# A patch stage with its inner weights four times on the partitions, one token bank and a new order of loads

## The diff under test

The patches and the hidden weights are stored four times on the 128 partitions, and hidden product m uses rows 32m to 32m+31 and a PSUM bank of its own. The residual product takes all 128 rows, with the residual weights in the first 32, the two biases in rows 96 and 97, where the patches hold ones, and zeros elsewhere. There is one token buffer instead of two. The first unit's patches are loaded first, and TensorE starts after three loads; the first weight matrix is loaded after the output weights have landed. VectorE rounds the first matrix ahead of all copies and the other two in halves after the first four copies. The transposes and spectrum products stand after a unit's tokens, the last ones after unit 7.

```diff
     nc, h, d, ident = core.nc, core.h, core.dram, core.ident
     hid_w, M = d["tok_wh"].shape[1], d["tok_wh"].shape[1] // P
-    rows, mrows = d["tok_wr"].shape[0], d["tok_wh"].shape[0]
+    ROWS = P // M
...
     with Layer(core, "tok") as L:
-        patch = L.sb("patch", [rows, TOK])
-        wh = L.sb("wh", [mrows, hid_w])
+        patch = L.sb("patch", [P, TOK])
+        wh = L.sb("wh", [P, hid_w])
         bh = L.sb("bh", [P, M])
         wo = L.sb("wo", [P, M, C])
-        wr = L.sb("wr", [rows, C])
+        wr = L.sb("wr", [P, C])
...
-        hid_ps = [L.ps(f"hid_ps{s}", [P, BANK]) for s in range(3)]
-        y_ps = [L.ps(f"y_ps{s}", [TT, UT // 2, BANK]) for s in range(2)]
+        hid_ps = [L.ps(f"hid_ps{m}", [P, BANK]) for m in range(M)]
+        y_ps = L.ps("y_ps", [TT, UT // 2, BANK])
...
-        loaded, ks_loaded, f_loaded, stored = (L.sem(n) for n in ("loaded", "ks_loaded", "f_loaded", "stored"))
+        loaded, out_loaded, ks_loaded, f_loaded, stored = (L.sem(n) for n in ("loaded", "out_loaded", "ks_loaded", "f_loaded", "stored"))
+        patch_loaded = [L.sem(f"patch_loaded{u}") for u in range(2)]
         w_loaded = [L.sem(f"w_loaded{n}") for n in range(3)]
...
-        PIECES = {1: (("turn", 0), ("turn", 1)), 2: (("turn", 2), ("turn", 3)), 3: (("turn", 4), ("turn", 5)),
-                  4: (("turn", 6), ("turn", 7)), 5: (("turn", 8), ("K", 0)), 6: (("spec", 0), ("spec", 1))}
+        PIECES = {1: (("turn", 0), ("turn", 1)), 2: (("turn", 2),), 3: (("turn", 3), ("turn", 4)), 4: (("turn", 5),),
+                  5: (("turn", 6), ("turn", 7)), 6: (("turn", 8), ("K", 0)), 7: (("spec", 0), ("spec", 1))}
         with nc.Block() as block:
 
             @block.sync
             def _(sp):
-                for dst, name in ((patch, "tok_x"), (wh, "tok_wh"), (bh, "tok_bh"), (wo, "tok_wo"), (wr, "tok_wr")):
+                sp.dma_start(patch[:, 0:UNIT], d["tok_x"][:, 0:UNIT]).then_inc(loaded, 16)
+                for dst, name in ((wh, "tok_wh"), (bh, "tok_bh")):
                     sp.dma_start(dst[:], d[name]).then_inc(loaded, 16)
-                for n, name in enumerate(jobs):
-                    sp.dma_start(w[n][:], d[name]).then_inc(w_loaded[n], 16)
+                for dst, name in ((wo, "tok_wo"), (wr, "tok_wr")):
+                    sp.dma_start(dst[:], d[name]).then_inc(out_loaded, 16)
+                sp.dma_start(patch[:, UNIT:2 * UNIT], d["tok_x"][:, UNIT:2 * UNIT]).then_inc(patch_loaded[0], 16)
+                sp.wait_ge(out_loaded, 32)
+                sp.dma_start(w[0][:], d[jobs[0]]).then_inc(w_loaded[0], 16)
+                sp.dma_start(patch[:, 2 * UNIT:], d["tok_x"][:, 2 * UNIT:]).then_inc(patch_loaded[1], 16)
+                for n in (1, 2):
+                    sp.dma_start(w[n][:], d[jobs[n]]).then_inc(w_loaded[n], 16)
...
             def _(pe):
                 def hidden(u):
 
+                    if u == 0:
+                        pe.wait_ge(loaded, 16 * 3)
+                    elif u <= 2:
+                        pe.wait_ge(patch_loaded[u - 1], 16)
                     for m in range(M):
-                        n = u * M + m
-                        if n >= 3:
-                            pe.wait_ge(hid_done, n - 2)
-                        nc.tensor.matmul(hid_ps[n % 3][:, 0:UNIT], wh[:, m * P:(m + 1) * P], patch[0:mrows, u * UNIT:(u + 1) * UNIT],
+                        if u >= 1:
+                            pe.wait_ge(hid_done, (u - 1) * M + m + 1)
+                        rows = slice(ROWS * m, ROWS * m + ROWS)
+                        nc.tensor.matmul(hid_ps[m][:, 0:UNIT], wh[rows, m * P:(m + 1) * P], patch[rows, u * UNIT:(u + 1) * UNIT],
                                          start=True, stop=True).then_inc(hid_ready, 1)
 
                 def tokens(u):
 
                     pe.wait_ge(hid_done, (u + 1) * M)
-                    if u >= 2:
-                        pe.wait_ge(y_free, u - 1)
+                    if u == 0:
+                        pe.wait_ge(out_loaded, 32)
+                    else:
+                        pe.wait_ge(y_free, u)
                     for t in range(UT):
-                        y = y_ps[u % 2][:, t // 2, (t % 2) * C:(t % 2 + 1) * C]
+                        y = y_ps[:, t // 2, (t % 2) * C:(t % 2 + 1) * C]
...
-                pe.wait_ge(loaded, 16 * 5)
                 hidden(0)
                 for u in range(NU):
                     if u + 1 < NU:
                         hidden(u + 1)
-                    for kind, g in PIECES.get(u, ())[:1]:
-                        prepare(kind, g)
                     tokens(u)
-                    for kind, g in PIECES.get(u, ())[1:]:
+                    for kind, g in PIECES.get(u, ()):
                         prepare(kind, g)
 
...
                         if u >= 2 and m == 0:
                             act.nop(nofuse=True)
                             act.wait_ge(y_ready, u - 1)
-                        nc.scalar.activation(hid[:, u % 2, m, :], hid_ps[n % 3][:, 0:UNIT], ACT.Silu,
+                        nc.scalar.activation(hid[:, u % 2, m, :], hid_ps[m][:, 0:UNIT], ACT.Silu,
...
-                act.wait_ge(loaded, 16 * 5)
+                act.wait_ge(loaded, 16 * 3)
...
-                    if u == 1:
+                    if u == 3:
...
-                    if u == 3:
+                    if u == 4:
...
                     dve.wait_ge(y_ready, u + 1)
-                    V.tensor_copy(h[:, u * UT:(u + 1) * UT, :], y_ps[u % 2][:].rearrange("p a (b c) -> p (a b) c", c=C)).then_inc(y_free, 1)
+                    V.tensor_copy(h[:, u * UT:(u + 1) * UT, :], y_ps[:].rearrange("p a (b c) -> p (a b) c", c=C)).then_inc(y_free, 1)
...
-                def weights(n):
+                def weights(n, part):
 
                     all_w = w[n][:]
                     blocks = all_w.rearrange("p t (n b) -> p (t n) b", b=BLOCK)
                     wide = [P, NB, BLOCK]
-                    dve.wait_ge(w_loaded[n], 16)
-                    st.then(V.reduce_max(wstep[:, n, :], blocks, AX.X, apply_absolute_value=True))
-                    st.then(V.tensor_scalar(wstep[:, n, :], wstep[:, n, :], 1.0 / W_QMAX, 1e-12, ALU.mult, ALU.max))
-                    st.then(V.reciprocal(inverse[:, n, :], wstep[:, n, :]))
-                    st.then(V.tensor_tensor(blocks, blocks, inverse[:, n, :].unsqueeze(2).broadcast_to(wide), ALU.mult))
-                    st.then(V.tensor_scalar(all_w, all_w, ROUND, ROUND, ALU.add, ALU.subtract))
-                    st.then(V.tensor_scalar(all_w, all_w, W_QMAX, -W_QMAX - 1.0, ALU.min, ALU.max))
-                    V.tensor_tensor(blocks, blocks, wstep[:, n, :].unsqueeze(2).broadcast_to(wide), ALU.mult).then_inc(w_ready, 1)
+                    if part == 0:
+                        dve.wait_ge(w_loaded[n], 16)
+                        st.then(V.reduce_max(wstep[:, n, :], blocks, AX.X, apply_absolute_value=True))
+                        st.then(V.tensor_scalar(wstep[:, n, :], wstep[:, n, :], 1.0 / W_QMAX, 1e-12, ALU.mult, ALU.max))
+                        st.then(V.reciprocal(inverse[:, n, :], wstep[:, n, :]))
+                        st.then(V.tensor_tensor(blocks, blocks, inverse[:, n, :].unsqueeze(2).broadcast_to(wide), ALU.mult))
+                    else:
+                        st.then(V.tensor_scalar(all_w, all_w, ROUND, ROUND, ALU.add, ALU.subtract))
+                        st.then(V.tensor_scalar(all_w, all_w, W_QMAX, -W_QMAX - 1.0, ALU.min, ALU.max))
+                        V.tensor_tensor(blocks, blocks, wstep[:, n, :].unsqueeze(2).broadcast_to(wide), ALU.mult).then_inc(w_ready, 1)
 
...
+                weights(0, 0)
+                weights(0, 1)
                 for u in range(NU):
-                    if u < 3:
-                        weights(u)
                     tokens(u)
-                    if u == 2:
+                    if u < 4:
+                        weights(1 + u // 2, u % 2)
+                    if u == 4:
                         dve.wait_ge(ks_loaded, 16 * 4)
                         angles()
-                    if u == 3:
+                    if u == 5:
                         terms()
-                    if u == 5:
+                    if u == 6:
                         dve.wait_ge(k_ready, 1)
                         V.tensor_copy(K[:], K_ps).then_inc(k_out, 1)
-                    if u == 6:
+                    if u == 7:
                         spectrum()
 
 
 
...
-    d["tok_x"] = np.concatenate([a["x"].reshape(-1, patch).T, np.ones((patch + 2, TOK), np.float32)])
-    d["tok_wh"] = a["L0_tok_W_h"].T
+    lanes = np.concatenate([a["x"].reshape(-1, patch).T, np.ones((patch, TOK), np.float32)])
+    copies = P // len(lanes)
+    d["tok_x"] = np.concatenate([lanes] * copies)
+    d["tok_wh"] = np.concatenate([a["L0_tok_W_h"].T] * copies)
     d["tok_bh"] = columns(a["L0_tok_b_h"])
     d["tok_wo"] = cm(a["L0_tok_W_o"].T)
```

(4 more changed lines are left out.)

## The program it belongs to

```python
xp = x.reshape(B, -1, 16)
x_cat = jnp.concatenate([xp, mask.reshape(B, -1, 16)], axis=-1)          # 32 features per token
hid = jax.nn.silu(jnp.einsum('bnf,if->bni', x_cat, W_h) + b_h)           # 512 inner features
out = jnp.einsum('bni,hi->bnh', hid, W_o) + b_o                          # 256 channels
h = out + jnp.einsum('bnf,hf->bnh', x_cat, W_r) + b_r

def lpbq_dequant(w):                                                     # the quantised layer's weights
    wb = w.reshape(O, I // 32, 32)
    s = jnp.maximum(jnp.max(jnp.abs(wb), axis=-1, keepdims=True) / 7, 1e-12)
    return (jnp.clip(jnp.round(wb / s), -8, 7) * s).reshape(O, I)
```

## The kernel as it stood

| | before |
|---|---|
| median of the timed runs | 3644.7 us |
| the profiled execution's own time | 3653.84 us |
| its span | 3652.1 us |
| TensorE busy in the span | 3019.9 us (83%) |
| VectorE busy | 1786.6 us (49%) |
| ScalarE busy | 1348.6 us (37%) |
| mean granted clock of TensorE | 0.908 |
| last token copy of the patch stage starts | 183.52 us |

### Profiler output for the unedited kernel

The page is one execution under the profiler, slowest core; times in us unless marked ns, Lnnn a source line. Parts: engine busy times, 40 slices in busy tenths (PEclk is TensorE's granted clock), DMA queues, the critical chain, the costliest instruction groups (busy, mean ns, idle before and its releaser), DMA issues. The chain is left out here.

```text
span 3652.1 us, 59885 instructions
## 1 busy us (share of the span) xinstructions
PE 3019.9 (83%) x20288; PEld 2134.3 (58%) x20289; DVE 1786.6 (49%) x3046; ACT 1348.6 (37%) x2240; POOL 901.2 (25%) x969
## 2 busy tenths in 40 slices
PE   7979565589898868788788887899997854899997
PEld 4556354366666633347555654566665323799996
DVE  3244433478888755873455555244446645111111
ACT  1145223244454435752343333333333010334342
POOL 0010145456566500000222211200000440233332
PEclk9889778689999969999899998999998877899999
DMA  1000144100000000000000000000000012666666
GB/s 56 26 6 0 57 139 144 38 2 2 2 2 2 2 26 0 0 0 15 1 0 0 0 0 12 6 9 9 11 9 21 5 62 86 219 185 177 183 180 155
DMA packets 67710, 168.75 MB, mean 46 GB/s; under 512 B 11107, under 2 KB 42454, under 8 KB 57243
## 3 DMA queue, kind: packets, MB, share of 16 engines
q1 hardware_dynamic: 50301, 138.16, 11.3%
q0 software_dynamic: 17280, 28.85, 4.2%
HBM read 137.02 MB, written 34.06 MB: 47 GB/s over the span
## 5 line engine op out<-in xcount | busy, mean ns | idle before, releaser
L830 DVE SCALAR_TENSOR_TENSOR h<-f2ex_y_ps,f_sel,h 125x256 f32 x512 | 212.3, 477 | 278.7 <-PE f2ex_y_ps L788 277.9
L1355 PE MATMUL f3ex_hid_ps<-f3ex_xT,f3ex_w_now 128*128 128x128 f32 x2240 | 266.8, 278 | 17.6 <-DMA f3ex_w<-in_f_w_dram 16.9
L1355 PEld LDWEIGHTS f3ex_hid_ps<-f3ex_xT,f3ex_w_now 128*128 128x128 f32 x2240 | 266.3, 195 | 21.7 <-issue 18.2
L1367 PE MATMUL f3ex_y_ps<-f3ex_w,f3ex_hidT 128*128 x1120 | 253.2, 379 | 0.0
L776 PE MATMUL f2ex_hid_ps<-f_xT,f2ex_w 128*128 x512 | 227.1, 587 | 8.7 <-DMA f2ex_w<-in_f_w_dram 8.7
L788 PE MATMUL f2ex_y_ps<-f2ex_w,f2ex_hid 128*125 128x256 f32 x1024 | 231.5, 379 | 0.0
L788 PEld LDWEIGHTS f2ex_y_ps<-f2ex_w,f2ex_hid 128*125 128x125 f32 x1024 | 192.0, 187 | 54.9 <-ACT f2ex_hid L813 29.2
L1367 PEld LDWEIGHTS f3ex_y_ps<-f3ex_w,f3ex_hidT 128*128 128x128 f32 x1120 | 207.5, 190 | 25.3
L1439 ACT ACTIVATE f3ex_hidT<-f3ex_hid_ps,f_b 128x128 f32<-128x128 f32 x560 | 155.9, 375 | 173.2 <-PE f3ex_hid_ps L1355 172.8
L3328 DVE COPY_PREDICATED m_a<-m_inside,m_a_ps 128x1024 f32<-128x1024 int32 x128 | 193.8, 1578 | 38.7 <-PE m_a_ps L3107 38.6
L1333 POOL DMA_INDIRECT f_y_rows<-f3ex_y,f_target x70 | 111.0, 1586 | 332.1 <-DVE f3ex_y L1414 329.1
(11 more groups left out here) (594 smaller groups left out, 6397.1 us busy)
## 6 DMA issues: line engine op xcount, KB each, us to landing
f3ex_w_now<-in_f_w_dram SPq DMA_DIRECT2D x70, 1024.0 KB
f0ex_w_now<-in_f_w_dram SPq DMA_DIRECT2D x40, 256.0 KB, 3.3
f3ex_w<-in_f_w_dram SPq DMA_DIRECT2D x1, 8192.0 KB, 28.6
f2ex_w<-in_f_w_dram SPq DMA_DIRECT2D x32, 128.0 KB, 2.1
f_x_rows<-f0p_keep SPq DMA_DIRECT2D x1, 4000.0 KB
m1ln_got<-f_y_rows SPq DMA_DIRECT2D x8, 500.0 KB
f_y_rows<-h SPq DMA_DIRECT2D x1, 4000.0 KB
f_x_rows<-f3p_keep SPq DMA_DIRECT2D x1, 4000.0 KB
```

Source lines behind the costliest of these rows:

```text
L830: ins = nc.vector.scalar_tensor_tensor(out=mine, in0=y, scalar=weight, in1=mine, op0=ALU.mult, op1=ALU.add)
L1355: ins = nc.tensor.matmul(hid_ps[at % 2][m // PER][:, m % PER, :], w1_now[:, at % W1_DEEP, k * F + m * P:k * F + (m + 1) * P], xT[:, at % 2 ...
L1367: ins = nc.tensor.matmul(y_ps[s][:], hidT[:, s, m, :], w2_sb[:, ds(e, 1), m * C:(m + 1) * C].rearrange("p a f -> p (a f)"), start=(m == 0) ...
```

## Expected

TensorE was taken to pace the patch stage: start, units, hidden products, transposes and waits end near 122 us, plus 14 of tail near 136 instead of 186; less 7 for clock falls, 43 us gained: 3601 us, range 3586 to 3622.

## Measured

Faster: a run takes 1.7% less time than it did.

The kernel takes 3584.5 us (3577.9 to 3588.9), against 3644.1 us for the kernel before beside it: 59.6 us less, a ratio of 0.9834 with a 95% interval from 0.9818 to 0.9849. The profiled execution took 3588.9 us with a span of 3587.2 us. That of the kernel before took 3653.84 us, above its timed runs (3642.0 to 3646.55), so its trace may show some microseconds more than its usual run.

What follows compares the result with a forecast made beforehand.

Steps and rivals of the forecast that it cites:

- Seven units of 10.3 us: Patch stage, TensorE: token products of seven units at full speed, 10.3 us each, counted from about 31 us on.
- The hidden products at 1.2 us a unit: Patch stage, TensorE: hidden products in four overlapping row groups take about 1.2 us a unit, against 6.85 at half speed.
- The clock: Patch stage: low-row products or waits drop it to 0.52, costing some 28 us with the slow start; denser work avoids most.
- 7 us taken off for the rest: Patch stage: allowance of 7 us for clock falls that remain, leaving 43 us gained.
- The start near 10 us: Patch stage: TensorE starts near 10 us instead of 23.2, awaiting only unit 0's patches, hidden weights and bias, roughly half a megabyte.
- second-unit token products near 31 us: Patch stage: they begin near 31 us, after a slow first unit and VectorE's first weight work ahead of the first copy.
- The tail of 14 us: End of patch stage: two spectrum products of 3.48 us each come last, with copies and stores behind them, 14 us.
- The way in which the change could have lost: Patch stage: one-bank waits for VectorE's copy every unit hold the clock at 0.52; end 205 us, 3664 us; slower given 0.03.
- the forecast end: End of the patch stage, forecast near 136 us instead of 186, before 7 us were taken off for remaining clock falls.

## Afterwards

### Why the prediction was right in its direction and too small

Forecast were 43 us less, 3601 us; measured were 59.6 us less, 3584.5 us, and in the traces 62.95 at the start of the next layer's work (VectorE's first operation there, from 190.51 to 127.56 us). **The main cause of the measured outcome is the rows that TensorE's products use in the patch stage.** With the hidden products put back on one row group and the residual product on 34 rows, and all else of the change kept, the stage ended 46.3 us later and the kernel took 3628.2 us, only 21.7 us less than the kernel before beside it. It works in two ways. Four hidden products in four row groups (sets of 32 rows) overlap, and the clock hardly falls: with them on one group alone the stage ended 28.5 us later, with 23.9 us at half clock instead of 3.4. And a residual product with as many rows as its neighbours spares TensorE a stop: on 34 rows alone it cost 9.4 us. The other 16.6 us are an earlier start and a shorter stretch up to the last token copy, less a longer tail behind it; of these only the order of the loads was put back alone, which moved the stage's end by 3.5 us and the timed runs by nothing clear of noise. What a single token buffer and the new places of the transposes are worth was not measured by itself.

Point by point:

- **"Seven units of 10.3 us" is the step that failed.** The forecast added up seven units of token products at 10.3 us each. It took the token products of the kernel before as they were, and put the effect of the wider residual product at nothing, without a reason. The rows before showed 0.33 us idle ahead of the weight load at every change between 34 and 128 rows. With 128 rows throughout they are gone: a tile takes 2.16 us instead of 2.54, a unit 8.6 instead of 10.3, some 12 us over seven units.
- The hidden products at 1.2 us a unit, from the overlap of the recurrent stage's 32-row products: right, 1.12 us measured.
- The clock: that most falls would go was right, but 7 us taken off for the rest was too much; 3.4 us at half clock cost 1.7. The reason given, denser work, is only part of it: with the hidden products on one row group TensorE was busy throughout the falls.
- The start near 10 us and second-unit token products near 31 us: they were at 6.4 and 26.3 us. The reason given, fewer bytes awaited, was the smaller part: the layout on 128 partitions alone brought the start from 23.2 to 12.4 us.
- The tail of 14 us was too short. From the last token copy to the next layer's first operation it is 22.0 us against 7.0; the forecast end lay 4.2 us ahead of that operation, so 17.8 us answer to the 14. Two spectrum products at 3.48 us left 7 us of the 14 for all copies and stores; the three stores of 250 KB, issued from 114.71 us, moved at about 104 GB/s, over 7 us for them alone.
- The way in which the change could have lost, a wait for the single token bank in each unit that holds the clock down, did not happen: TensorE waited 0.36 us for the bank in the whole stage, behind the first unit.

The errors: 12 us from the units, 4.7 from the second unit's start and 5.3 from the clock, less about 4 from the tail, make 18 of the 20 us by which the next layer began earlier than forecast (62.95 less 43).

### What to carry to other kernels

Look at how many rows each of TensorE's products uses, not only at how long it takes: small contractions belong into different row groups side by side, and a product with a few rows between full ones may be cheaper padded with zeros. Loads for such operands may gain as well, even with four times the bytes. What was moved behind the last token product had nothing beside it, and the tail grew by 15.0 us: ask what could hide such work and its stores.

### What the runs showed of the hardware

- A change between 34 and 128 rows keeps the next weight load idle for 0.33 us at full clock (175.78 to 178.32 us before) and 0.65 us at half clock (116.45 us before); from 128 to 128 rows it runs 0.21 us ahead of its product.
- 2.9 MB on 128 partitions were all there at 12.37 us, 1.1 MB with patches and residual weights on 34 partitions only at 23.22 us.
- The clock fell to half while TensorE was busy throughout, during or right behind hidden products in one row group (0.57 over 50 to 58 us), though not in every unit. With four row groups and the residual product on 34 rows it stayed at 1.00 from 18 to 115 us.
